# A mixer and MLP layer on one core: SiLU by ScalarE's own function in one group a step, with a new prologue and a first step of its own

## The chip, the cores and the metric

The kernel runs on one core of a Trainium2 chip. The metric is the device time of the whole program in microseconds (us), taken as the median of several runs. The engines are TensorE (PE; its weight loads are PEld), VectorE (DVE), ScalarE (ACT), GpSimd (POOL) and SyncE (SP), which issues most of the transfers.

## The reference

Sixteen sequences of 256 tokens with 128 channels go through one layer:

```
xn = layernorm(x)
s  = attn(xn)                      # RMSNorm, then a Mamba2 mixer, then a memory of 50 tokens
g  = silu(mlp(xn))                 # three +1/-1 matrices, 128 -> 512 -> 512 -> 128, relu between
out = x + s * g

# in attn: in_proj gives z (256), xBC (512), dt (4)
xBC = silu(conv4(xBC) + conv_b)    # four taps over time, each channel apart
dt  = softplus(dt + dt_bias); dA = exp(dt * -exp(A_log))
h_t = h_{t-1} * dA_t + (dt_t * x_t) B_t;  y_t = C_t h_t + D * x_t
y   = rmsnorm(y * silu(z)) @ out_w.T
# a score per token picks up to 50 tokens; every token attends to them (softmax), a gate mixes it in
s   = xn + y + gate * retrieved
```

The recurrence is computed in closed form over two blocks of 128 tokens: exp of differences of cumulative sums of dt*A (decay), times the products C B (scores), times dt*x.

## The kernel before, in words

The program is written by hand for each engine. All engines run the same loop over the sequences b = 0 to 15, one step each, with semaphores between them; the functions `step` and `last_step` of each engine list what it does in a step and in which order. An engine does its list strictly in order.

A step works on several sequences at once. Sequence b + 1 goes through the input side: TensorE transposes its normalized x (`norm_T`), ScalarE and VectorE split it into two fp16 halves (`xT_high`, `xT_low`), and TensorE multiplies it with the weights (`dt_proj`, `conv_proj` in two halves, `z_proj`). VectorE adds the taps of the convolution (`conv`, L1078, twelve instructions a step). GpSimd makes softplus of dt out of a chain of small products (`softplus`) and splits the cumulative sums in three bf16 parts (`split_cum`), which SyncE lays out anew by DMA. Sequence b goes through the mixer (`scores`, `segment`, `decay_exp`, `mixing`, `recur`, `gated`) and the first two MLP layers (`layer1`, `layer2`, `hidden_high`, `hidden_low`). Sequence b - 1 gets `layer3`, `out_proj` and its RMS (`squares`, `square_sum`, `sum_squares`, `mean_square`, `rms`, `y_out`). Sequence b - 2 picks its tokens, b - 3 computes its attention weights (`logits`, `least`, `soft_exp`, `attention`, `attention_T`, `attention_out`), and b - 4 is mixed and stored (`retrieve`, `gate_tanh`, `retrieved`, `final`). Sequence b + 2 gets its layernorm statistics (`stats`, `mean_var`, `norm`, `normed`).

What matters here:

- SiLU is built from Tanh: ScalarE writes tanh(x/2) (`conv_tanh` L771 twice a step, `z_tanh` L776), and VectorE computes (tanh + 1) * x (`conv_silu` L1092 twice a step, `z_gate` L1097). So every SiLU is twice the reference's. D is therefore halved, dt/8 is used in place of dt for the scaled x (`dt8`, L1409), and eps of the RMS is scaled.
- `xch` (x), `bc` (B and C) and `zg` (z) are the tiles that these write.
- TensorE's `sum_squares` (L478) waits for GpSimd's `sqs` (L1426), and `z_proj` (L408) for VectorE's first half of the convolution, since it writes the same PSUM bank. `retrieve` (L607) waits for ScalarE's `atT` (L864).
- The prologue comes ahead of the loop. In it the weights are transposed on TensorE, evicted by VectorE (L994, L996), and multiplied with each other (`weight_products`); GpSimd fills all constants.

## Time and profile before

| what | value |
|---|---|
| runs | 404.68, 397.08, 397.55 us |
| median | 397.55 us |
| the profiled execution | 398.32 us |
| its span | 396.6 us |
| mean granted clock of TensorE in it | 0.977 |

The profile is that of one execution. The span runs from the first to the last instruction; the execution's own time is 1.7 us longer. Times in rows are microseconds from the span's start. The rows further down name a line of the kernel, the engine, the operation and the tiles as output<-input.

### The profile page before, as it was taken

The numbers are of one execution on the slowest core, as the hardware profiler recorded it, in microseconds if no ns is written. First come the engines' busy times: TensorE is split into PE (matmuls) and PEld (weight loads), VectorE is DVE, ScalarE is ACT, GpSimd is POOL, SyncE is SP. The second block draws the span as 40 slices with busy tenths as digits, with TensorE's granted clock in tenths as the row PEclk, the third lists the DMA queues.
The fourth block names the chain that finished last, engine by engine and source line by source line (L and its number), as shares of the span: only waits on it lengthen the run. The fifth ranks groups of instructions, "written<-read, shape, count | busy, mean of one in ns | idle before, by whom it ended". The sixth has DMA issues, their size and how long they took to land.

```text
span 396.6 us, 8748 instructions
## 1 busy us (share of the span) xinstructions
PE 351.7 (89%) x2616; PEld 248.5 (63%) x2616; DVE 305.4 (77%) x839; ACT 243.0 (61%) x659; POOL 291.2 (73%) x786
## 2 busy tenths in 40 slices
PE   1367989898999999999999999999999999999995
PEld 1235665666676767676666766667676767566673
DVE  2784878697979788797969897688979696797643
ACT  2323666577767577667657676667667576655542
POOL 4975858675868879787878879686878878754463
PEclk9999999899999989999989999899999999899999
DMA  5200000000000100100010100001000000000001
GB/s 112 70 0 17 1 16 0 17 1 17 0 16 3 28 2 1 29 3 27 2 29 2 29 2 13 18 2 30 2 16 2 15 2 15 2 14 2 14 16 41
DMA packets 14759, 6.22 MB, mean 16 GB/s; under 512 B 4180, under 2 KB 14712, under 8 KB 14712
## 3 DMA queue, kind: packets, MB, share of 16 engines
q1 hardware_dynamic: 12648, 5.64, 5.1%
q8 instruction: 21, 0.34, 0.4%
q10 hardware_dynamic: 2064, 0.02, 0.3%
q14 instruction: 26, 0.21, 0.2%
HBM read 3.36 MB, written 2.10 MB: 14 GB/s over the span
## 4 chain that ended last, share of the span: by engine, by line
POOL 35%; PE 26%; DVE 18%; issue 13%; ACT 5%; DMA 1%; POOLq 0%; DVEq 0%; ACTq 0%
DVE acc L1078 6%; POOL sp L1403 3%; POOL sp L1402 3%; POOL base L1443 3%; POOL dtx L1380 2%; PE bank L607 2%; POOL fin L1459 2%; ACT h_hi L794 2%; PE bank L478 2%; DVE h_lo L1105 2%; POOL sqs L1426 2%; POOL lnw L1359 2%; POOL lt L1363 2%; POOL obuf L1463 2%; PE bank L537 2%
## 5 line engine op out<-in xcount | busy, mean ns | idle before, releaser
L1078 DVE SCALAR_TENSOR_TENSOR acc<-bank,cw,acc 128x253 f32<-128x253 f32 (+2 forms) x192 | 78.4, 471 | 0.9 <-ACT acc L765 0.9
L537 PE MATMUL bank<-h_hi,k 128*128 128x256 f16 x256 | 59.7, 274 | 0.0
L538 PE MATMUL bank<-h_lo,k 128*128 128x256 f16 x256 | 59.4, 273 | 0.0
L1105 DVE SCALAR_TENSOR_TENSOR h_lo<-bank,h_hi 128x512 f16<-128x512 f32 x64 | 44.0, 688 | 18.5 <-ACT h_hi L794 17.7
L1113 DVE TENSOR_TENSOR mix<-decay,bank 128x512 f32<-128x512 f32 x48 | 31.3, 680 | 15.4 <-ACT decay L800 15.4
L794 ACT ACTIVATE h_hi<-bank 128x512 f16<-128x512 f32 x64 | 37.8, 593 | 6.7 <-PE bank L538 4.9
L800 ACT ACTIVATE decay<-bank 128x512 f32<-128x512 f32 x48 | 29.0, 605 | 17.9 <-PE bank L453 17.9
L537 PEld LDWEIGHTS bank<-h_hi,k 128*128 128x128 f16 x256 | 25.8, 101 | 12.4 <-issue 10.2
L765 ACT ACTIVATE acc<-bank,cb_sb,cw 128x256 f32<-128x256 f32 x64 | 31.1, 575 | 1.8 <-PE bank L401 1.8
L1403 POOL TENSOR_TENSOR sp<-sp 128x8 f32<-128x8 f32 x112 | 24.4, 218 | 8.8
L1402 POOL TENSOR_TENSOR sp<-sp,nums 128x8 f32<-128x8 f32 x112 | 23.8, 213 | 8.8
L464 PE MATMUL bank<-mix,dtx 128*64 128x256 f32 x128 | 27.9, 394 | 0.0
L538 PEld LDWEIGHTS bank<-h_lo,k 128*128 128x128 f16 x256 | 25.1, 98 | 4.0
L771 ACT ACTIVATE cth<-acc 128x512 f32<-128x512 f32 x32 | 20.1, 629 | 9.4 <-DVE acc L1078 9.4
L1380 POOL TENSOR_TENSOR dtx<-xtok,dt 128x512 f32<-128x512 f32 x16 | 17.6, 1099 | 10.5 <-ACT xtok L805 6.9
L1431 POOL TENSOR_TENSOR rstd<-rt,nums 128x2 f32<-128x2 f32 x16 | 11.2, 700 | 18.9 <-DVE rt L1130 18.9
L805 ACT ACTIVATE xtok<-bank 128x512 f32<-128x512 f32 x16 | 9.6, 597 | 22.2 <-PE bank L425 22.2
L399 PE MATMUL bank<-xT_hi,wt_hi 128*128 128x256 f16 x64 | 18.6, 291 | 3.3 <-DVE raw L1058 3.3
L857 ACT ACTIVATE ex<-bank,mn 128x50 f32<-128x50 f32 x32 | 9.3, 297 | 19.1 <-DVE mn L1172 19.1
L451 PE MATMUL bank<-seg_r,seg_l 15*128 15x512 bf16 x48 | 19.5, 407 | 0.7 <-ACT decay L800 0.6
L468 PE MATMUL bank<-mix,dtx 128*64 128x128 f32 x128 | 19.5, 276 | 0.0
L525 PE MATMUL bank<-xT_hi,k 128*128 128x256 f16 x64 | 18.8, 320 | 0.0
(230 smaller groups left out, 1131.5 us busy)
## 6 DMA issues: line engine op xcount, KB each, us to landing
xall<-in_L_attn_x SPq DMA_DIRECT2D x16, 128.0 KB, 2.3
out<-obuf SPq DMA_DIRECT2D x16, 128.0 KB, 1.9
seg_r<-parts SPq DMA_DIRECT2D x48, 2.0 KB
inw_ld<-in_L_attn_in_w SPq DMA_DIRECT2D x1, 384.0 KB
k_ld<-in_L_ffn_k SPq DMA_DIRECT2D x1, 256.0 KB, 3.1
seg_l<-parts SPq DMA_DIRECT2D x16, 6.0 KB
outw_ld<-in_L_attn_out_w SPq DMA_DIRECT2D x1, 128.0 KB, 4.2
gatew_ld<-in_L_attn_gate_w SPq DMA_DIRECT2D x1, 128.0 KB, 3.9
```

Source lines behind the costliest of these rows:

```text
L464: mm(pY[i * HD:(i + 1) * HD, c * T:(c + 1) * T], dtx[:, 0, h * HD:(h + 1) * HD], mix[:, 0:2, h, :], start=True, stop=False, tile_position= ...
L537: mm(o, k1_16[:, k, m * P:(m + 1) * P], h1_hi[:, k, :], start=k == 0, stop=False)
L538: last = mm(o, k1_16[:, k, m * P:(m + 1) * P], h1_lo[:, k, :], start=False, stop=k == FB - 1)
L765: go(acc[:, c, :], src[:, i * T:(i + 1) * T], ACT.Identity, bias=cb_sb[:, c:c + 1], scale=cw[:, c, TAPS - 1:TAPS]).then_inc(S["acc_ready"], 1)
L794: go(dst[:, 2 * half:2 * half + 2, :], F[half][:, :].rearrange("p (c t) -> p c t", c=2), ACT.Relu).then_inc(S[ready], 1)
L800: go(decay[:, k, :, :], pS(b, k)[:, :].rearrange("p (h t) -> p h t", h=HEADS), ACT.Exp).then_inc(S["decay_ready"], 1)
L1078: v.scalar_tensor_tensor(acc[:, c, late:], src[:, i * T:(i + 1) * T - late], cw[:, c, k:k + 1], acc[:, c, late:], ALU.mult, ALU.add).then_ ...
L1105: v.scalar_tensor_tensor(lo[:, c, :], F[half][:, :].rearrange("p (c t) -> p c t", c=2), 0.0, hi[:, c, :], ALU.max, ALU.subtract).then_inc( ...
L1113: v.tensor_tensor(mix[:, k, :, :], decay[:, k, :, :], pG[:, k * P:(k + 1) * P].unsqueeze(1).broadcast_to([P, HEADS, P]), ALU.mult).then_in ...
L1380: g.tensor_tensor(dtx[:, :, :].rearrange("p j (h d) -> p (j h) d", h=HEADS), xtok[:, :, :].rearrange("p j (h d) -> p (j h) d", h=HEADS), d ...
L1402: link(g.tensor_tensor(sp[:, 7, :], sp[:, 7, :], num(f"atanh{t}", P, W), ALU.add))
L1403: link(g.tensor_tensor(sp[:, 7, :], sp[:, 7, :], sp[:, 6 if t else 5, :], ALU.mult))
```

## The change

It has these parts.

1. ScalarE computes every SiLU by its own function: `conv_tanh` and `z_tanh` become `conv_silu` and `z_silu` with `ACT.Silu`, and VectorE's `conv_silu` and `z_gate` are gone, as are the tiles `cth`, `zth` and `dt8`. `zg` gets a second buffer. D, dt and eps are used as they are.
2. ScalarE's order puts the three Silu with only copies between them. `soft_exp` goes from the middle of the step to its end, `attention` on VectorE goes behind `gated`, and `attention_T` and `attention_out` go into the next step.
3. At a step's start TensorE does `norm_T` ahead of `layer3`, and `dt_proj` ahead of `retrieve` and `sum_squares`. ScalarE does `xT_high` right behind `x_out`.
4. The prologue: the norm_w and dt weight rows load first in ScalarE's DMA queue; VectorE fills the constants by memset; GpSimd does two norms in a row, with a second buffer for `mv`, `lt` and `lnw`, and keeps `keep_norm` for later; the second seven weights and the products are evicted by ScalarE (`weights_out`, `products_out`); the k matrices are converted later, in pieces.
5. Step 0 gets its own list, `first_step`, on each engine. It contains the cumulative sums of sequence 0, the second weight products and the late constants.

The core of the diff:

```
@@ scalar
-            def conv_tanh(n, half):
+            def conv_silu(n, half):
                 act.wait_ge(S["conv_step"], 12 * n + 6 * half + 6)
-                act.wait_ge(S["xbc_ready"], 2 * n)
-                go(cth[:, 2 * half:2 * half + 2, :], acc[:, 2 * half:2 * half + 2, :], ACT.Tanh, scale=0.5).then_inc(S["cth_ready"], 1)
...
+                go(dst, acc[:, 2 * half:2 * half + 2, :], ACT.Silu).then_inc(S["xbc_ready"], 1)
-            def z_tanh(n):
+            def z_silu(n):
...
-                go(zth[:, :, :], pA[:, :].rearrange("p (c t) -> p c t", c=2), ACT.Tanh, scale=0.5 / WS).then_inc(S["zth_ready"], 1)
+                go(zg[:, n % 2, :, :], pA[:, :].rearrange("p (c t) -> p c t", c=2), ACT.Silu, scale=1.0 / WS).then_inc(S["zg_ready"], 1)
@@ scalar, prologue
-            conv_tanh(0, 0)
-            z_tanh(0)
-            cum_out(0)
-            conv_tanh(0, 1)
+            weights_out()
+            conv_silu(0, 0)
             normed(1)
+            z_silu(0)
+            products_out()
@@ scalar, step
-            conv_tanh(b + 1, 0)
-            z_tanh(b + 1)
+            conv_silu(b + 1, 0)
+            z_silu(b + 1)
                 cum_out(b + 1)
-                if has(b, -ATTEND):
-                    soft_exp(b - ATTEND)
                 if has(b, -PICK):
                     vectors_out(b - PICK)
-                conv_tanh(b + 1, 1)
+                conv_silu(b + 1, 1)
                 if has(b, 2):
                     normed(b + 2)
                 hidden_high(b, 1, 1)
                 if has(b, -ATTEND):
-                    attention_out(b - ATTEND)
+                    soft_exp(b - ATTEND)
@@ tensor, prologue
             conv_proj(0, 0, 1)
-            z_proj(0, 0)
             pe.wait_ge(S["weights_in"], 16 * N_W)
             transpose_weights(7, N_JOBS - 7)
-            pe.wait_ge(S["w_ev"], N_JOBS)
-            pe.wait_ge(S["consts"], N_CONSTS)
-            cum(0)
+            z_proj(0, 0)
             weight_products()
@@ vector, prologue
+            dve.wait_ge(S["small_in"], 16 * N_SMALL)
+            dt_raw(0)
             small_weights()
-            dt_raw(0)
...
             dt_recip(0)
+            conv(0, 0)
             mlp_weights()
-            conv(0, 0)
-            weights_out()
-            conv_silu(0, 0)
             conv(0, 1)
-            z_gate(0)
-            products_out()
-            conv_silu(0, 1)
+            mlp_weights_2(0)
@@ gpsimd
-                g.tensor_tensor(dt8[:, :], sp[:, 8, :], num("1/8", P, W), ALU.mult).then_inc(S["dt8_ready"], 1)
@@ gpsimd, prologue
+            early_constants()
             norm(0)
+            norm(1)
             pool.wait_ge(S["w_dve"], 2)
             pool.wait_ge(S["w_small"], 8)
             softplus(0)
-            norm(1)
+            keep_norm(0)
+            segment_constants()
             split_cum(0)
@@ sync and scalar, loads
-            w(dtw_ld[:, :], in_w[6 * P:NIN, :], "in_w_in")
-            w(nw_col[:, :], norm_w.rearrange("(p a) -> p a", a=1), "in_w_in")
+            act.dma_start(nw_col[:, :], norm_w.rearrange("(p a) -> p a", a=1)).then_inc(S["in_w_in"], 16)
+            act.dma_start(dtw_ld[:, :], in_w[6 * P:NIN, :]).then_inc(S["in_w_in"], 16)
```

The order on ScalarE across the end of a step from step 4 on, before (ex is soft_exp, h_hi the last hidden_high of a step, xtok begins the next step):

```order
L857 ACTIVATE ex,sm<-bank,mn 128x50 x2
L848 ACTIVATE m_all<-bank 128x50
L850 ACTIVATE vv_all<-bank,rm 50x256
L771 ACTIVATE cth<-acc 128x512
L751 ACTIVATE xn<-xall,lt 128x128 x2
L794 ACTIVATE h_hi<-bank 128x512
L864 ACTIVATE atT<-bank 50x256
L805 ACTIVATE xtok<-bank 128x512
L820 ACTIVATE ysq<-yg 128x512
L811 ACTIVATE gth<-bank,norms 128x128 x2
L814 ACTIVATE glin<-bank,norms 128x128 x2
L745 ACTIVATE xT_hi<-bank 128x256
```

The same place after the change:

```order
L805 ACTIVATE bc<-acc 128x512
L778 ACTIVATE xn<-xall,lt 128x128 x2
L829 ACTIVATE h_hi<-bank 128x512
L892 ACT_TABLE_LOAD
L892 ACTIVATE ex,sm<-bank,mn 128x50 x2
L840 ACTIVATE xtok<-bank 128x512
L772 ACTIVATE xT_hi<-bank 128x256
L855 ACTIVATE ysq<-yg 128x512
L846 ACTIVATE gth<-bank,norms 128x128 x2
L849 ACTIVATE glin<-bank,norms 128x128 x2
L899 ACTIVATE atT<-bank 50x256
```

ex moved from ahead of h_hi to behind it, with a load of ScalarE's function table ahead of it; xT_hi moved up; atT moved from ahead of xtok to behind glin. The other load of a step stands ahead of its first Silu, behind sT:

```order
L879 ACTIVATE sT<-bank 128x50
L805 ACT_TABLE_LOAD
L805 ACTIVATE xch<-acc 128x512
L811 ACTIVATE zg<-bank 128x512
L817 ACTIVATE parts<-bank 4x256
L818 ACTIVATE craw<-bank 4x256
```

Before, sT was followed by cth and zth with no load.

On TensorE, at the start of a step, behind layer3, before (L488 is out_proj, L376 norm_T, L607 and L609 retrieve, L478 sum_squares, L384 dt_proj):

```order
L488 MATMUL bank<-out_wT,yg 128x128
L489 MATMUL bank<-out_wT,yg 128x128
L376 MATMUL bank<-ident,xn 128x128 x2
L607 MATMUL bank<-vv_all,atT 128x256 x2
L609 MATMUL bank<-gate1T,yTall 128x128 x2
L478 MATMUL bank<-ones,sqs 128x1 x2
L384 MATMUL bank<-wt_hi,xT_hi 128x4
```

The same place after (L594 is attention_T, L382 to L384 dt_proj):

```order
L486 MATMUL bank<-out_wT,yg 128x128
L487 MATMUL bank<-out_wT,yg 128x128
L594 MATMUL bank<-ident,at 50x128 x2
L382 MATMUL bank<-wt_hi,xT_hi 128x4
L383 MATMUL bank<-wt_lo,xT_hi 128x4
L384 MATMUL bank<-wt_hi,xT_lo 128x4
L382 MATMUL bank<-wt_hi,xT_hi 128x4
L383 MATMUL bank<-wt_lo,xT_hi 128x4
L384 MATMUL bank<-wt_hi,xT_lo 128x4
L607 MATMUL bank<-vv_all,atT 128x256 x2
L609 MATMUL bank<-gate1T,yTall 128x128 x2
L476 MATMUL bank<-ones,sqs 128x1 x2
```

attention_T came in, dt_proj moved ahead of retrieve, and norm_T is gone from here, as it now precedes layer3.

## Rows read from the trace of the kernel before

**Rows 1.** Busy line of TensorE on the page: us, share of the span, instructions.

```profile
PE 351.7 (89%) x2616; PEld 248.5 (63%) x2616; DVE 305.4 (77%) x839; ACT 243.0 (61%) x659; POOL 291.2 (73%) x786
```

**Rows 2.** Stretches: from:to, length, busy us of each engine, PEclk, DMA share, GB/s.

```profile
110.80:353.90 243.10, 231.85 (x1783) 166.64 (x1783) 199.73 (x548) 164.08 (x449) 193.01 (x506) 0.97 0.04 12
```

**Rows 3.** Waits of TensorE from 110.8 to 353.9: us, times, longest.

```profile
PE bank L408 <- DVE acc L1078: 5.5, 10, 0.6
PE bank L478 <- POOL sqs L1426: 4.1, 7, 0.6
```

**Rows 4.** Timeline of ScalarE in step 9: start, duration of the group, [idle before].

```profile
222.41 0.60 ACT L805 ACTIVATE xtok<-bank 128x512 f32<-128x512 f32 x1 [1.48 <-PE bank L425]
...
224.47 0.38 ACT L745 ACTIVATE xT_hi<-bank 128x256 f16<-128x256 f32 x1
...
238.53 0.30 ACT L857 ACTIVATE ex<-bank,mn 128x50 f32<-128x50 f32 x1 [1.25 <-DVE mn L1172]
...
240.84 0.59 ACT L794 ACTIVATE h_hi<-bank 128x512 f16<-128x512 f32 x1
241.45 0.38 ACT L864 ACTIVATE atT<-bank 50x256 f32<-50x256 f32 x1
```

**Rows 5.** Timeline of TensorE in step 9 and at the start of step 10.

```profile
221.72 0.66 PE L425 MATMUL bank<-ident,xch 128*128 128x128 f32 x4
...
224.37 1.13 PE L607 MATMUL bank<-vv_all,atT 50*128 50x256 f32 x4
...
225.97 0.50 PE L478 MATMUL bank<-ones,sqs 128*128 128x1 f32 x4
...
235.03 0.28 PE L408 MATMUL bank<-xT_hi,wt_hi 128*128 128x256 f16 x1 [0.55 <-DVE acc L1078]
...
242.62 0.66 PE L425 MATMUL bank<-ident,xch 128*128 128x128 f32 x4
```

**Rows 6.** Timeline of GpSimd, from one dtx to the next.

```profile
312.54 1.03 POOL L1380 TENSOR_TENSOR dtx<-xtok,dt 128x512 f32<-128x512 f32 x1
...
334.45 1.04 POOL L1380 TENSOR_TENSOR dtx<-xtok,dt 128x512 f32<-128x512 f32 x1
```

**Rows 7.** Single lines of the kernel: duration ns min/median/max, first and last start.

```profile
L1097 DVE SCALAR_TENSOR_TENSOR zg<-zth,bank x16: 671/689/689, 29.4 to 355.5; 128x512 f32<-128x512 f32 x16
...
L1092 DVE SCALAR_TENSOR_TENSOR xch<-cth,acc x16: 673/820/1021, 26.4 to 351.1; 128x512 f32<-128x512 f32 x16
...
L771 ACT ACTIVATE cth<-acc x32: 621/630/632, 22.8 to 351.5; 128x512 f32<-128x512 f32 x32
...
L1447 POOL TENSOR_TENSOR base<-base,yall x16: 721/940/1271, 110.9 to 387.3; 128x256 f32<-128x256 f32 x16
```

**Rows 8.** Timeline of ScalarE in the prologue: its only table load, and what followed.

```profile
5.85 1.28 ACT L751 ACT_TABLE_LOAD   x1 [5.85 <-issue]
9.19 0.88 ACT L751 ACTIVATE xn<-xall,lt 128x128 f32<-128x128 f32 x2 [2.06 <-POOL lt L1367]
```

**Rows 9.** Timeline of the prologue and of step 0's start and end.

```profile
12.05 0.34 DVE L1005 TENSOR_SCALAR cw<-cw_ld 128x16 f32<-128x16 f32 x1
...
15.86 0.40 PE L399 MATMUL bank<-xT_hi,wt_hi 128*128 128x256 f16 x1 [3.28 <-DVE raw L1058]
...
20.37 2.41 DVE L1078 SCALAR_TENSOR_TENSOR acc<-bank,cw,acc 128x253 f32<-128x253 f32 x6
...
22.85 0.40 PE L408 MATMUL bank<-xT_hi,wt_hi 128*128 128x256 f16 x1 [4.24 <-DVE acc L1078]
...
24.48 0.20 POOL L1406 TENSOR_TENSOR a_sb<-sp,negA 128x8 f32<-128x8 f32 x1
...
32.60 1.11 PE L425 MATMUL bank<-ident,xch 128*128 128x128 f32 x4 [0.39 <-DVE wvv L996]
...
35.23 0.17 PE L384 MATMUL bank<-wt_hi,xT_hi 128*128 128x4 f16 x1 [1.08 <-DVE xT_lo L1052]
...
49.71 0.66 PE L425 MATMUL bank<-ident,xch 128*128 128x128 f32 x4
```

More of the change, by code:

```diff
@@ L258, in num, with steps @@
             return a.broadcast_to([p, *free])
-        def steps(step, last_step):
-            for b in range(NB - 1):
+        def steps(first_step, step, last_step):
+            first_step(0, 0, 0)
+            for b in range(1, NB - 1):
                 step(b, b % 2, b // 2)
@@ L332, in step @@
                     store(b - BLEND)
-            steps(step, step)
+            steps(step, step, step)
             for r in range(NB - BLEND, NB):
@@ L633, in step @@
                     out_proj(b - 1)
-                norm_T(b + 1)
+                if has(b, -BLEND):
+                    attention_T(b - BLEND)
+                dt_proj(b + 1, 1 - par)
                 if has(b, -BLEND):
@@ L677, in last_step @@
                 segment(b, 0)
+                attention_T(b - 4)
                 segment(b, 1)
@@ L720, in last_step @@
                 retrieve(b)
-            steps(step, last_step)
+            steps(first_step, step, last_step)
         @block.scalar
@@ L893, in step @@
                     mlp_tanh(b - 1)
-                xT_high(b + 1, 1 - par)
+                if has(b, -BLEND):
+                    attention_out(b - BLEND)
                 if has(b, -PICK):
@@ L970, in last_step @@
                 gate_tanh(b)
-            steps(step, last_step)
+            steps(first_step, step, last_step)
         @block.vector
@@ L1299, in last_step @@
                 final(b)
-            steps(step, last_step)
+            steps(first_step, step, last_step)
         @block.gpsimd
@@ L1368, in norm @@
-                link(g.tensor_tensor(lt[:, 4, :], lt[:, 2, :], num("1/2", P, TJ), ALU.pow))
+                if has(n, -2):
+                    pool.wait_ge(S["xn_ready"], TJ * (n - 1))
+                mean, var = mv[:, n % 2, :, 0], mv[:, n % 2, :, 1]
+                t, f = lt[:, n % 2, :, :], lnw[:, n % 2, :, :]
+                link(g.tensor_tensor(t[:, 0, :], var, num("eps", P, TJ), ALU.add))
+                link(g.tensor_tensor(f[:, 0, :], t[:, 0, :], num("-1/2", P, TJ), ALU.pow))
+                link(g.tensor_tensor(t[:, 1, :], var, f[:, 0, :], ALU.mult))
@@ L1468, in _, with first_step @@
             softplus(0)
-            norm(1)
+            keep_norm(0)
+            segment_constants()
             split_cum(0)
+            def first_step(b, par, half):
+                scale_x(b)
+                keep_norm(b + 1)
+                softplus(b + 1)
+                norm(b + 2)
+                keep_norm(b + 2)
+                split_cum(b + 1)
+                late_constants()
             def step(b, par, half):
-                pool.wait_ge(S["dt8_ready"], b + 1)
                 scale_x(b)
@@ L1506, in last_step @@
                 final(b - 1)
-            steps(step, last_step)
+            steps(first_step, step, last_step)
 _INS = ['x', 'norm_w', 'in_w', 'conv_w', 'conv_b', 'dt_bias', 'A_log', 'D_param', 'gnorm_w', 'out_w',
```

298 lines of the change are left out of this document (181 added, 117 removed).

## The prediction

> **What bounds the kernel now.** I read the page's busy shares first: TensorE is busy 351.7 of 396.6 us [rows 1]. Then the stretch table, cut at the start of each step (the first of the x-by-token transposes of L425): over steps 4 to 14, 243.1 us, TensorE is busy 231.85 us and idle 11.3 us [rows 2]. So in the steady part all idle time of TensorE is worth 1.0 us a step. The wait list names the two places: z_proj waits 5.5 us for the convolution on VectorE, sum_squares 4.1 us for GpSimd's sum [rows 3]. Other engines matter only through these waits.
>
> A step lasts 243.1 / 11 = 22.1 us. The granted clock has a mean of 0.97 there [rows 2], which is 0.03 x 243 = 7 us of TensorE work lost to its lower level; without that a step is about 21.5 us. It comes in two kinds. In the step that starts at 221.72 TensorE sets the pace: 242.62 - 221.72 = 20.9 us [rows 5]. In others GpSimd does, from one dtx to the next: 334.45 - 312.54 = 21.9 us [rows 6].
>
> Ahead of the steady part stands a start-up of 32.6 us before the first x-by-token and 17.1 us of step 0 (32.60 to 49.71 [rows 9]), in which TensorE mostly waits.
>
> **The change, part by part.** The sum is made against the profiled execution's own 398.32 us (span 396.6 and 1.7 around it); the median of the runs is 397.55, 0.8 lower.
>
> *VectorE's three products a step go.* zg takes 0.69 and xch 0.82 us [rows 7], and bc is made as xch is: about 2.2 us a step. VectorE has no queue there that TensorE waits for except one: its convolution before z_proj. That convolution hangs on a chain that begins at sum_squares, and the removed products lie outside it. Value for TensorE: 0 from this alone, at most the 0.5 us a step of [rows 3].
>
> *ScalarE's three Tanh become three Silu.* A Tanh of this size takes 0.63 us [rows 7]; the same elements pass, so I take no difference (bounds 0.04 us either way, as h_hi, of the same size, takes 0.59 [rows 4]).
>
> *ScalarE gets two table loads a step.* In the order after, one stands ahead of the Silu group and one ahead of the next Exp; before, the whole program has one. It takes 1.28 us [rows 8], so 15 steps x 2 x 1.28 = 38 us more on an engine with 243 busy. What a load costs beyond its own length the trace bounds only loosely: the next instruction came 2.06 us after it, but the row gives that to GpSimd [rows 8]. Bounds 0 and 2.06 us; I take 0, since the named releaser explains the gap fully. The Trainium skill (ScalarE: Activation LUTs, "What ACT_TABLE_LOAD costs") speaks against this: about 1283 ns, where the trace agrees with 1.28, and about 1380 ns of drain besides, which no row here shows. By that page each step would be 1.4 us longer than in my sum.
>
> Is a load hidden? The first is: it needs nothing new, and it takes the place of soft_exp and of its wait of 1.25 us ahead of 238.53 [rows 4]. The second is not. It stands behind the last h_hi of a step and ahead of soft_exp, xtok, xT_hi, ysq, gth, glin and atT, and TensorE's retrieve needs atT. I add it up from the start of that h_hi: 0.59 for it (240.84), 1.28 for the load, about 0.6 for two ex of 0.30 with their accumulator reads, 2.06 for xtok to glin (222.41 to 224.47), 0.38 for xT_hi, 0.38 for atT, together 5.3 [rows 4, 8], less 0.1 as neighbours overlap. So atT is there 5.2 us after the start of h_hi.
>
> *The loop that this closes.* From retrieve to sum_squares 225.97 - 224.37 = 1.60 [rows 5]; from sum_squares to z_proj, by rt, rstd, yall, decay, h_hi, h_lo, the ranks and the convolution, 235.03 - 225.97 = 9.06 [rows 5]; from z_proj to the last h_hi 240.84 - 235.03 = 5.81 [rows 4, 5]; from there to atT 5.2; 0.1 for the handover. Sum 21.8 us. Against it stands TensorE's own pace: 20.9 us is kept and could fall to 20.4 without the z_proj wait. GpSimd's pace falls from 21.9 by the dt/8 product (0.2) and by base, which was stretched from 0.72 to 0.94 while VectorE multiplied two SBUF tiles [rows 7]: 21.5. The largest of the three wins: 21.8 us, 0.3 more than the 21.5 of before. Eleven steps: +3.3 us. Bounds: 21.0, if the chain is shorter than its parts, gives -5.5; 21.8 + 2.06 gives +26.
>
> TensorE's moved work (norm_T earlier, attention_T across the step's boundary) costs nothing in sum. It takes the yg wait and some of the sqs wait off TensorE, as sum_squares now stands later; but rt is then late for GpSimd by the same time, which it has spare at 21.8. Steps 1 to 3 have no or little attention: the load stands ahead of the sp Exp there, beside TensorE's work: 0.
>
> *Start-up.* The norm_w and dt-row loads go to the head of ScalarE's DMA queue, and the constants to VectorE's memsets, but the first x^T is set by GpSimd's ten-step norm, which is unchanged: no gain by itself (bounds 0 to 1). Then the order on VectorE decides. conv_proj waited 3.28 us until 15.86 for raw, which stood behind the small weights (cw at 12.05) [rows 9]; now raw comes first, and conv_proj starts near 12.5. The small weights then end near 16, and the convolution follows at once near 16.2 in place of 20.37, since the k conversions moved behind it: -4.2. So z_proj moves from 22.85 to 18.6. TensorE's weight products wait for seven copies that are now ScalarE's (from 16 on, 0.35 each), so they run to about 22. softplus starts when the small weights are there and GpSimd has finished norm(1), near 15.8, and takes 6 us: a_sb near 22 instead of 24.48 [rows 9]. Then cum, and x-by-token at 23.4 where it was 32.60: the five VectorE copies, the gate and the second product set are no longer ahead of it. dt_proj follows at 26.2 instead of 35.23: -9.0. Step 0 keeps its VectorE chain (two convolutions, three mix, h_lo, ysum, yg; 14.5 us from dt_proj to the next x-by-token at 49.71 [rows 9]) and gains 0.4 for the k conversions and products put in: -8.6 us. Bounds: -4.2, the one shift with nothing else in its way, and -10.
>
> *Last step.* soft_exp with its load now precedes xtok: +0.5 (bounds 0 and 1.3).
>
> Sum: 398.32 - 8.6 + 3.3 + 0.5 = 393.5; on the scale of the median 392.7 us.
>
> **The rivals.** About 2% (389.6 and 405.5 us) is what a measurement of this kernel can tell from no change.
>
> A, the forecast: start-up shorter, steps slightly longer on ScalarE's chain, 392.7.
>
> B, the chain through atT is not closed, and GpSimd or TensorE sets 21.2 us: for it speaks that ScalarE waits before xtok, gate and sp in every step and can catch up; against it, that these waits lie behind the load. 398.3 - 8.6 - 3.3 - 0.8 = 385.6.
>
> C, slower: each load at the step's boundary stops ScalarE for longer than 1.28 us, up to the 2.06 us that [rows 8] leave open. It decides where it exceeds 0.5 us, as then twelve steps x 0.5 eat what A gains. At 1.0 us: 392.7 + 12 = 404.7; at 2.06: 417. The skill's drain named above would be this mechanism at 1.4 us, 409.
>
> D, the start-up gain does not arrive: ScalarE's new copies, the rows DMA or TensorE's lower clock in its first 40 us hold x-by-token back, and only the 4.2 us of z_proj remain, partly eaten in step 0: 398.
>
> **How the numbers follow.** A 0.46, B 0.22, D 0.18, C 0.14. Low end: B and 1 us, 384.5. High end: C at 1.0 us, 404.7, as 405. Outside lie the worse half of C and a few per cent of B. Faster by over 2%: B's 0.22 less a little, and the lower quarter of A: 0.32. Slower by over 2%: two thirds of C and a little: 0.12. Within: 0.56.
>
> **What would show it.** Right: 32 more table loads of 1.28 us, each followed at once by its activation; x-by-token of step 0 near 23 and of step 1 near 41; in steps 4 to 14 a wait of retrieve (L607) for atT of 0.5 to 0.9 us a step, steps of 21.8 us, no DVE time in zg, bc and xch. Wrong: idle time of ScalarE behind a load (C); no wait at L607 and steps near 21 (B); x-by-token of step 0 later than 27 (D).

## The result, and the profile after

The changed kernel takes 384.75 us (median of 4 runs, 381.14 to 388.42) where the kernel before took 397.31 beside it. The ratio is 0.962, with a 95% interval of 0.958 to 0.966: faster by about 3.8%. The forecast was 392.7 us, a gain of 4.9 where 12.6 were measured, and the time lies 0.25 us above the low end of the range. The ratio leaves out the runs that were disturbed as a whole (387.44 and 388.42 us here, 404.68 before) and stands for a gain of 15 us. The profiled execution is one of 381.14 us with a span of 379.4, and it is compared with the profiled execution of before, 398.32 and 396.6. So the two traces have 17.2 us to account for, more than the medians.

The page's busy line and clock line of the changed kernel:

```profile
PE 341.5 (90%) x2600; PEld 244.7 (64%) x2616; DVE 270.1 (71%) x803; ACT 276.0 (73%) x703; POOL 272.2 (72%) x746
...
PEclk9999999999999999999999999999999999999998
```

Against [rows 1] VectorE has lost 35 us and ScalarE has gained 33, and TensorE, whose work is nearly the same, is busy for 10 us less. That last number can't come from removed instructions. The clock line of the page says where to look: TensorE had its full clock in every slice but the last.

Cut at ScalarE's xtok, which follows the x-by-token transposes, the difference of 17.2 us splits as follows.

| stretch | before | after | difference | forecast |
|---|---|---|---|---|
| start to xtok of step 1 | 50.40 | 41.53 | -8.9 | -8.6 |
| steps 1 to 3 | 61.45 | 59.28 | -2.2 | 0 |
| steps 4 to 14 | 243.17 | 236.26 | -6.9 | +3.3 |
| xtok of step 15 to the end | 41.58 | 42.33 | +0.8 | +0.5 |

The start-up came as forecast; the steady part has the other sign. Here are the eleven steps 4 to 14 of the kernel before, from xtok to xtok (length, TensorE busy and instructions, granted clock, DMA share, GB/s). These rows are the same execution as [rows 2], cut finer:

```profile
111.85:132.79 20.94, 20.20 (x166) 1.00 0.03 8
132.79:155.65 22.86, 22.26 (x166) 0.93 0.05 13
155.65:176.89 21.24, 20.46 (x166) 1.00 0.06 15
176.89:198.81 21.92, 20.63 (x166) 1.00 0.05 14
198.81:222.41 23.60, 22.19 (x166) 0.93 0.05 13
222.41:243.31 20.90, 20.20 (x166) 1.00 0.06 15
243.31:266.64 23.33, 22.19 (x166) 0.93 0.05 13
266.64:287.94 21.30, 20.41 (x166) 1.00 0.06 15
287.94:309.86 21.92, 20.63 (x166) 1.00 0.03 8
309.86:331.75 21.89, 20.61 (x166) 1.00 0.03 8
331.75:355.02 23.27, 22.10 (x162) 0.93 0.03 8
```

and of the changed kernel:

```profile
100.81:122.27 21.46, 20.39 (x165) 1.00 0.03 8
122.27:143.73 21.46, 20.44 (x164) 1.00 0.05 14
```

Read the clock column first. Of the eleven steps of before, four have a mean clock of 0.93, each from one stretch of 3.4 us at the lower of the two levels, 1.2 GHz. Those four last 23.3 us on average.

Then read the seven others by the step ahead of each. Three follow a step with such a stretch (those that start at 155.65, 222.41 and 266.64), and they last 20.9 to 21.3 us. Three follow a step without one (176.89, 287.94, 309.86), and each of them lasts 21.9. The first, 20.94, follows a step in which GpSimd had waited 3.2 us for xtok. 21.9 is GpSimd's pace, from one dtx to the next [rows 6]: in the three steps of 21.9 GpSimd is busy for 17.86 us, and its wait for VectorE's rt is 0.94 us, the shortest of the trace. When the clock holds TensorE back, the loop through GpSimd loses less than TensorE does, so the step behind a stretch gives up to 1.0 us back. Undisturbed, the kernel before would settle at 21.9 us a step. The mean of the seven, 21.44, is too low for that, as it has the short steps behind the stretches in it.

An estimate from these rows: without any stretch, steps 4 to 14 of before would take 20.93 + 10 x 21.91 = 240.0 us, so the four stretches cost 243.2 - 240.0 = 3.1 us. After the change all eleven steps have a clock of 1.00 and last 21.48 us on average, nine of them 21.46 to 21.48. So of the 6.9 us that steps 4 to 14 have won, about 3.8 come from a settled step that is 0.45 us shorter, and about 3.1 from the stretches that are gone. No execution of the kernel before without stretches was profiled, so this split is not shown by a run. Its executions of 396.03 to 396.17 us beside e13, with a mean clock of 0.989 against 0.977 in the profiled one of 398.32, point the same way: 9.5 us less at the lower level, about three stretches, are worth 2.2 us, or 0.8 each.

One more stretch, at 74.4 us, lies in step 2 of before, and this step went from 22.11 to 20.49 us: most of the -2.2 of steps 1 to 3. Two executions of the changed kernel were profiled, this one and e5's, with mean clocks of 0.996 and 0.991. Its others have 0.971 to 0.980, so by these means 15 to 22 us at the lower level, at places that no trace shows.

Waits of TensorE in the changed kernel from 99.9 to 336 (in all, times, longest), to be read against [rows 3]:

```profile
PE bank L406 <- DVE acc L1159: 6.5, 11, 0.7
PE bank L607 <- ACT atT L899: 3.5, 11, 0.3
```

The wait for sqs is gone, as sum_squares stands later in TensorE's order. The new wait for atT is 0.33 us a step. Each of the two waits comes in every step, where before the waits for acc and for sqs came in 10 and 7 of the eleven.

ScalarE around a step's boundary, the stretch that [rows 4] show of before:

```profile
205.95 0.58 ACT L829 ACTIVATE h_hi<-bank 128x512 f16<-128x512 f32 x1
206.54 1.28 ACT L892 ACT_TABLE_LOAD   x1
207.84 0.30 ACT L892 ACTIVATE ex<-bank,mn 128x50 f32<-128x50 f32 x1
...
208.41 0.60 ACT L840 ACTIVATE xtok<-bank 128x512 f32<-128x512 f32 x1
...
210.67 0.39 ACT L899 ACTIVATE atT<-bank 50x256 f32<-50x256 f32 x1
```

TensorE and GpSimd in the same step (compare [rows 5, 6]):

```profile
211.11 1.13 PE L607 MATMUL bank<-vv_all,atT 50*128 50x256 f32 x4 [0.33 <-ACT atT L899]
212.72 0.50 PE L476 MATMUL bank<-ones,sqs 128*128 128x1 f32 x4
221.66 0.28 PE L406 MATMUL bank<-xT_hi,wt_hi 128*128 128x256 f16 x1 [0.59 <-DVE acc L1159]
```

```profile
210.27 1.04 POOL L1453 TENSOR_TENSOR dtx<-xtok,sp 128x512 f32<-128x512 f32 x1
211.27 0.72 POOL L1497 TENSOR_TENSOR sqs<-ysq 128x256 f32<-128x256 f32 x1
213.49 0.70 POOL L1502 TENSOR_TENSOR rstd<-rt,nums 128x2 f32<-128x2 f32 x1 [1.50 <-DVE rt L1192]
...
231.74 1.04 POOL L1453 TENSOR_TENSOR dtx<-xtok,sp 128x512 f32<-128x512 f32 x1
```

The load of 1.28 us at 206.54 ends at 207.82, and the Exp starts at 207.84: nothing is lost behind it. GpSimd now waits 1.50 us for rt where it waited 0.94, and it is busy for 16.86 us a step and not 17.86. So it follows the loop and no longer sets it; its own pace would be about 21.46 - 0.56 = 20.9 us, an estimate from these two waits.

The prologue after, on VectorE, TensorE and ScalarE (compare [rows 9]):

```profile
4.98 1.51 PE L354 MATMUL bank<-ident,inw_ld 128*128 128x128 f32 x6 [4.98 <-DMA inw_ld<-in_L_attn_in_w]
...
14.59 2.43 DVE L1159 SCALAR_TENSOR_TENSOR acc<-bank,cw,acc 128x253 f32<-128x253 f32 x6
...
16.97 1.28 ACT L805 ACT_TABLE_LOAD   x1
17.07 0.39 PE L406 MATMUL bank<-xT_hi,wt_hi 128*128 128x256 f16 x1 [0.47 <-DVE acc L1159]
```

TensorE's first matmul waits for the weights until 4.98, where it waited until 7.38 for norm_w; the convolution starts at 14.59 (20.37 before) and z_proj at 17.07 (22.85).

### The profile page after: what moved, and what is told of

Read it like the earlier page. It is cut to its first block, busy times and chain, and to the rows that moved or that the text cites. A ratio compares the mean times of both kernels' runs of the same rounds, so it can differ in the third digit from the quotient of the medians.

```text
span 379.4 us, 8652 instructions
## 1 busy us (share of the span) xinstructions
PE 341.5 (90%) x2600; PEld 244.7 (64%) x2616; DVE 270.1 (71%) x803; ACT 276.0 (73%) x703; POOL 272.2 (72%) x746
## 4 chain that ended last, share of the span: by engine, by line
PE 31%; ACT 26%; DVE 26%; issue 9%; POOL 6%; DVEq 0%; another core or an unknown queue 0%; ACTq 0%; POOLq 0%
DVE acc L1159 8%; PE bank L607 5%; DVE h_lo L1167 5%; ACT L892 4%; DVE beats L1215 4%; PE bank L609 3%; DVE mix L1175 3%; PE bank L535 3%; ACT h_hi L829 3%; ACT decay L835 2%; PE bank L536 2%; ACT xn L778 2%; PE bank L568 2%; PE bank L415 2%; POOL rstd L1502 2%
## 5 line engine op out<-in xcount | busy, mean ns | idle before, releaser
L462 PE MATMUL bank<-mix,dtx 128*64 128x256 f32 x128 | 26.0, 399 | 0.0
L1453 POOL TENSOR_TENSOR dtx<-xtok,sp 128x512 f32<-128x512 f32 x16 | 17.1, 1068 | 5.9 <-ACT xtok L840 5.9
L905 ACT ACTIVATE gate<-bank 128x256 f32<-128x256 f32 x16 | 6.1, 384 | 20.8 <-PE bank L609 20.8
L607 PE MATMUL bank<-vv_all,atT 50*128 50x256 f32 x64 | 18.0, 402 | 3.5 <-ACT atT L899 3.5
L805 ACT ACT_TABLE_LOAD x16 | 20.5, 1283 | 0.3
L449 PE MATMUL bank<-seg_r,seg_l 15*128 15x512 bf16 x48 | 18.5, 385 | 1.4 <-ACT decay L835 1.0
L1514 POOL TENSOR_SCALAR base<-xall,norms 128x128 f32<-128x128 f32 x32 | 18.9, 595 | 0.0
L399 PE MATMUL bank<-xT_hi,wt_lo 128*128 128x256 f16 x64 | 18.5, 289 | 0.0
```

The lines of the kernel that those rows point to most:

```text
L462: mm(pY[i * HD:(i + 1) * HD, c * T:(c + 1) * T], dtx[:, 0, h * HD:(h + 1) * HD], mix[:, 0:2, h, :], start=True, stop=False, tile_position= ...
L607: mm(pR(r)[:, j * 2 * D:(j + 1) * 2 * D], atT[:, r % 2, j * P:(j + 1) * P], vv_all[:, r, :], start=j == 0, stop=False)
```

## The experiments

Theory 1 at this point: the steady step of 21.46 us is ScalarE's loop through atT, and what was won there is the absence of the low-clock stretches. The experiments first split the change, then push on the loop, then on the clock. Their expectations were written under this theory and take the mean of all steps at the full clock for the undisturbed step.

### The SiLU part alone (e1)

The kernel before, with its old prologue, given the changed kernel's SiLUs and step orders:

```diff
-                go(cth[:, 2 * half:2 * half + 2, :], acc[:, 2 * half:2 * half + 2, :], ACT.Tanh, scale=0.5).then_inc(S["cth_ready"], 1)
+                go(dst, acc[:, 2 * half:2 * half + 2, :], ACT.Silu).then_inc(S["xbc_ready"], 1)
...
                 x_by_token(b)
+                norm_T(b + 1)
...
+                if has(b, -BLEND):
+                    attention_T(b - BLEND)
+                dt_proj(b + 1, 1 - par)
...
                     sum_squares(b - 1)
-                dt_proj(b + 1, 1 - par)
...
-                if has(b, -ATTEND):
-                    attention_T(b - ATTEND)
```

> The kernel before with the Silu part and its order in the steps alone; prologue and step 0 are those of before. Theory 1 (the new prologue and first step give 8.8 us, read from the start of the second step's xtok at 41.5 instead of 50.4 us, and the steady step is paid by ScalarE's chain through atT): 8 to 9 us slower than the changed kernel, about 390 us, x-by-token of step 0 near 32, steps 4 to 14 of 21.5 us with a wait of retrieve for atT of 0.3 us. Rival (all of the gain is the start-up, the Silu part is worth nothing or costs): 395 us or more. Rival (the Silu part carries most of it): under 387 us.

Measured: 389.14 us (388.89 to 389.73), ratio 0.981 [0.978, 0.984]. Its xtok of step 0 stands at 33.19, near the 33.75 of before, and its steps look like those of the changed kernel (xtok to xtok):

```profile
130.03:151.53 21.50, 20.56 (x166) 1.00 0.05 14
```

So the SiLU part alone is worth 8 us, and it is the part that removes the low clock: this execution has none before 385.4 us. It also has the shorter settled step, 21.49.

### The prologue alone (e2)

The changed kernel's prologue and first step, with Tanh, VectorE's three products and the step orders of before:

```diff
-                go(dst, acc[:, 2 * half:2 * half + 2, :], ACT.Silu).then_inc(S["xbc_ready"], 1)
+                go(cth[:, 2 * half:2 * half + 2, :], acc[:, 2 * half:2 * half + 2, :], ACT.Tanh, scale=0.5).then_inc(S["cth_ready"], 1)
```

> The changed kernel with SiLU by Tanh and VectorE's products as before, and the steps in the order of before; the new prologue and first step stay. Theory 1: 8 to 9 us faster than the kernel before, about 388.5 us, steps 4 to 14 as before (20.9 and 21.9 us in turn), no wait for atT at retrieve. Rival (the start-up carries all): 382 to 385 us. Rival (the start-up gain needs VectorE freed of the products): above 392 us.

Measured: 392.58 us (391.31 to 399.22), ratio 0.988 [0.984, 0.993]. xtok of step 1 stands at 41.28, so the start-up gain of 9.1 us is there at that point. By xtok of step 15 (349.55 where it was 355.02) only 5.5 are left, because this kernel has the low clock more often than the kernel before: five stretches in steps 4 to 14 and three ahead of them.

```profile
127.22:150.26 23.04, 22.26 (x166) 0.93 0.05 13
150.26:171.53 21.27, 20.47 (x166) 1.00 0.06 15
```

Most of the loss lies in steps 1 to 3 (64.7 us against 61.4), which have two of the three early stretches. In steps 4 to 14 the fifth stretch cost only 0.4 us (243.5 against 243.2): each step behind a stretch takes 21.3 us, and the one that follows a step without a stretch takes 21.95.

The two parts apart are worth 0.019 and 0.012 of the time, both together 0.038. What is missing, 0.007 or 3 us, is about what the clock took in e2; no run shows that it is the same.

### No table loads (e3)

```diff
-                go(dst, acc[:, 2 * half:2 * half + 2, :], ACT.Silu).then_inc(S["xbc_ready"], 1)
+                go(dst, acc[:, 2 * half:2 * half + 2, :], ACT.Tanh).then_inc(S["xbc_ready"], 1)
```

(and the same for z). It computes another activation than the reference, so its time is that of the changed kernel without its 32 switches.

> The changed kernel with Tanh in place of Silu in the same three instructions, so that no table has to be switched (the activation computed is another function, the work is the same). Theory 1 (the load at the step's end is on the chain that ends at retrieve): the wait for atT goes, the step falls from 21.46 to about 21.1 us, where TensorE with its wait for z_proj or GpSimd sets it; 11 steps, about 4 us less than the changed kernel, 377 us. Rival (loads are hidden): no change, 381 us. Rival (a load costs much more than its 1.28 us): 370 us or less.

Measured: 378.8 us (376.83 to 380.58), ratio 0.954 [0.948, 0.960]. The steps fell to 21.36, by 0.1 and not by the 0.3 expected, and TensorE still waits for atT:

```profile
PE bank L406 <- DVE acc L1159: 6.4, 11, 0.6
PE bank L607 <- ACT atT L899: 2.3, 10, 0.2
```

With the load gone from the boundary, xtok waits 0.75 us for TensorE's x-by-token transposes instead, and atT is hardly earlier. So the 32 added loads of 1.28 us, 41 us of ScalarE's time, cost a tenth of a microsecond a step in the steady part and 2 to 3 us in all (spans of 377.6 and 379.4 us; ratios of 0.954 and 0.962, with intervals that overlap).

### Half a microsecond more at the boundary (e4)

```diff
     hidden_high(b, 1, 1)
+    act.wait_ge(S["consts"], N_SEG)
+    go(scr[:, :, :], mask[:, :, :], ACT.Copy)
     soft_exp(b - ATTEND)
```

> The changed kernel with one more ScalarE copy (128x512, about 0.5 us) between the last h_hi of a step and the table load. Theory 1: all of it is on the chain, 11 steps x 0.5 = 5.5 us more than the changed kernel, 386.6 us, and the wait for atT at retrieve grows from 0.3 to 0.8 us. Rival (ScalarE has room there, the wait at retrieve is not what sets the step): no change.

Measured: 401.19 us (398.23 to 403.89), ratio 1.011 [1.003, 1.019]. The expected 0.5 us a step is there and is the small part of it:

```profile
101.54:123.50 21.96, 20.55 (x163) 1.00 0.03 7
123.50:147.01 23.51, 22.12 (x162) 0.93 0.05 13
...
192.48:217.17 24.69, 23.78 (x163) 0.86 0.04 12
```

```profile
PE bank L608 <- ACT atT L900: 8.6, 11, 0.8
```

An undisturbed step is 21.96, which is 0.5 more: the loop through atT is closed. The copy makes TensorE wait 0.8 us a step for atT instead of 0.33, and the low clock is back in six of the eleven steps, costing 1.5 us for a stretch of 3.4 and 2.7 for one of 6.8. Here nothing is given back, as the loop runs through TensorE itself: the four undisturbed steps behind a stretch take 21.96 and 21.97 too. Fourteen copies of 0.5 us are 7 us; by the ratios, 1.011 and 0.962, this kernel is some 19 us slower than the changed one.

### Both kernels again (e5, e6)

> The changed kernel once more, profiled again. Theory 1 (the steady steps of the changed kernel are 21.46 us because ScalarE's loop closes through atT, and most of what the loop won over the kernel before is that its TensorE shows no stretches at the lower clock): the execution with a mean clock near 0.996 shows none before the last 10 us and takes 381 to 382; an execution with a lower mean clock shows such stretches again, each lengthening its step by 1.5 to 2.4 us, so 385 to 389. Theory 2 (the clock is a mark only, the work itself got shorter by 0.6 us a step): steps of 21.46 with stretches as well as without.

> The kernel before once more, profiled again, to see whether the four stretches at the lower clock between 110 and 354 us are there in another execution. Theory 1: yes, 3 to 5 of them, steps of 21.4 to 21.5 without and 23.0 to 23.9 with one, 396 to 398 in all. Theory 2: they come and go by chance, and a run without them takes 390.

e5: 382.75 us (380.10 to 388.19), and the profiled one (380.1) has steps of 21.46 with no stretch at the lower clock from 30.2 to 375.0 us. e6: 398.28 us (397.00 to 400.21), ratio 1.002 [0.999, 1.004]; its steps again come in two kinds, 20.9 to 21.9 and 23.0 to 24.1 us, with four stretches between 110 and 355, three of 3.4 us and one of 6.8. No execution of the kernel before, in all the comparisons, came under 395.9 us. So the stretches belong to the schedule, though their places shift, and theory 2 of e6 falls. Theory 2 of e5 (the work itself got shorter) is not tested by e5, whose steps have no stretches. It is half right: in e6 again, from step 5 on, the two undisturbed steps that follow an undisturbed one take 21.91 us, and the four behind a stretch 20.9 to 21.3. The executions of e5 with a lower mean clock took 381.52 us (0.980), 383.98 (0.971) and 388.19 (0.978), where theory 1 gave them 385 to 389; they were not profiled.

### Orders that move a wait (e7, e8)

e7, atT ahead of the MLP's function on ScalarE:

```diff
     squares(b - 1)
-    mlp_tanh(b - 1)
     attention_out(b - BLEND)
+    mlp_tanh(b - 1)
```

> The changed kernel with atT copied ahead of gate_tanh's and the MLP's functions on ScalarE, so that the product that retrieves (L607) no longer waits 0.33 us a step for it. Theory 1 (this wait closes the loop of 21.46): the wait goes, the step falls to 21.1 to 21.2 and the time by 3 to 4 us to 377 to 378; what is late next is VectorE's acc (L406, 0.6 a step). Rival (GpSimd's loop through sqs and rstd is as late): the step stays at 21.4 and a wait for GpSimd's sqs shows at the sum of squares. Second rival: the clock, as with the 0.5 us of e4: stretches at the lower level, 385 or more.

Measured: 380.5 us (379.44 to 385.51), ratio 0.957 [0.953, 0.960]. The step is 21.35, a gain of 0.1 and not of 0.3: atT now waits for its own transposes on TensorE. (The profiled execution is the one of 385.51 us. Its steps 4 to 14 have the full clock; it has 17 us at the lower level behind them, from 349.1.)

```profile
ACT atT L899 <- PE bank L594: 8.7, 11, 0.9
```

e8, sum_squares ahead of retrieve on TensorE:

```diff
+    sum_squares(b - 1)
     retrieve(b - BLEND)
-    sum_squares(b - 1)
```

> The changed kernel with TensorE's sum of squares of the step before ahead of the product that retrieves. GpSimd's squares came at 212.0 in the profiled step, the retrieving product began at 211.1, so TensorE now waits 1.2 us for GpSimd and later finds atT ready. Theory 1 (ScalarE through atT is the loop, GpSimd next behind it): the wait moves from atT to sqs and the step is 20.9 to 21.5, time 376 to 382. Rival (a wait of 1 us in one piece brings the lower clock back): stretches at the lower level in most steps, 23 us a step with one, 390 to 400.

Measured: 400.16 us (395.70 to 403.24), ratio 1.002 [0.997, 1.006]. The rival's case:

```profile
100.23:121.50 21.27, 20.63 (x165) 1.00 0.03 8
121.50:147.16 25.66, 23.83 (x165) 0.87 0.04 12
147.16:168.43 21.27, 20.64 (x166) 1.00 0.05 14
...
214.89:237.34 22.45, 20.63 (x165) 1.00 0.05 14
```

```profile
PE bank L476 <- POOL sqs L1497: 8.0, 7, 1.3
```

The steps of 21.27 look 0.2 us faster than the changed kernel's, but they are no settled steps: but for the first, each follows a step with a stretch. Step 9, undisturbed behind an undisturbed one, takes 22.45 us, with a wait of 1.27 us for sqs. GpSimd's dtx of that step and the next stand at 216.75 and 239.20, again 22.45 apart, and no two in a row between 100 and 331 us are closer. So a loop through GpSimd sets this order's pace, 1.0 us above the changed kernel's. On top of it five of the eleven steps have the lower clock, four of them for 6.8 us, each of which makes a step 2.7 to 3.2 us longer than 22.45. An edit of two lines takes back the whole gain, about half of it by the pace (10 x 1.0 us) and half by the clock; this split is an estimate from the rows of one execution.

### Which part of the SiLU edit removes the low clock (e9, e10, e13, e14)

e9, the kernel before with only TensorE's dt_proj ahead of sum_squares:

```diff
-    sum_squares(b - 1)
     dt_proj(b + 1, 1 - par)
+    sum_squares(b - 1)
```

> The kernel before with one edit on TensorE alone: the dt projection of the next block (L384's product) ahead of the sum of squares of the last one (L478) instead of behind it, as it stands in the changed kernel; Tanh, the three products and the old prologue stay. Theory 1 (the low-clock stretches of the kernel before come with TensorE's two waits in a step, 0.6 us for GpSimd's sqs and 0.6 us for VectorE's acc, and the change took away the first by this order): the wait at L478 shrinks to under 0.2 us, the stretches between 110 and 354 us go, 388 to 392. Rival (the stretches come with the Tanh form, its three products on VectorE, whatever the order of TensorE): they stay, 396 to 398.

Measured: ratio 1.005 [1.001, 1.009]; one of its ten executions took 1750.81 us and is left out of the ratio. The wait for sqs comes in 7 steps as before, 0.46 us each and not 0.59, and three stretches at the lower clock stay in the steady part. The order alone doesn't do it. But the wait did not shrink to under 0.2, so that the stretches come with this wait is not refuted: all three begin 0.8 to 0.9 us after it ends. Undisturbed steps that follow one another take 21.8 to 22.1 us, GpSimd's pace again.

e10 puts three products of 128x512 a step back on VectorE, into a buffer that nobody reads:

```diff
+    again(0)
     hidden_low(b, 1, 1)
     gated(b)
+    again(1, 2)
     attention(b - ATTEND)
```

> The changed kernel with three VectorE products of 128x512 a step put back where the three stood (one ahead of the last h_lo, two behind yg), into a scratch buffer that nobody reads. The forecast put these 2.2 us a step at nothing. Theory 1 (VectorE has room but not there: xT_lo and raw come 1.4 us later and TensorE's dt projection waits for them): a new wait of 0.5 to 1.3 us a step on TensorE at the dt projection, steps of 22 and the lower clock again, 392 to 402. Rival (VectorE's room hides them, as forecast): 381 to 383, steps of 21.46.

Measured: 434.83 us (432.58 to 438.86), ratio 1.095 [1.087, 1.102]. The direction was expected, the size by no means, and the wait is not where theory 1 put it:

```profile
PE bank L595 <- DVE at L1250: 14.8, 10, 2.1
```

```profile
148.39:173.22 24.83, 23.77 (x166) 0.86 0.05 13
173.22:199.39 26.17, 23.86 (x166) 0.87 0.04 12
199.39:226.12 26.73, 23.87 (x167) 0.87 0.04 11
```

at, the attention's weights, now stand behind two products, and attention_T has TensorE idle for up to 2.1 us near the head of each step. From step 6 on each step has the lower clock, for 6.8 us or more.

e13 puts the same three products where the trace of the changed kernel shows VectorE idle:

```diff
+    again(0)
     hidden_low(b, 1, 1)
     gated(b)
...
     mlp_out(b - 1)
+    again(1)
     mean_square(b - 1)
     retrieved(b - BLEND)
+    again(2)
```

> The three VectorE products of 128x512 put back into the changed kernel, this time where its trace shows VectorE idle: one ahead of the last h_lo (2.1 us idle), one ahead of rt (1.0 us), one behind fin0 (0.7 us). Theory 1 (e10 cost 49 us because at, and with it TensorE's transposes of the attention, stood behind two products, not because of VectorE's 2.2 us as such): steps of 21.4 to 21.7, no low clock, 380 to 385: the products are worth nothing where they are covered. Rival (VectorE's extra load as such brings the waits and the low clock of the kernel before): 395 to 400.

Measured: 385.32 us (383.74 to 392.05), ratio 0.966 [0.958, 0.974]. Steps of 21.7 us and one stretch at the lower clock; steps 4 to 14 take 240.9 us, 4.6 more than in the changed kernel. GpSimd is busy for 17.55 us a step where it was 16.86, and its wait for rt is 1.03 us where it was 1.50: the products run beside GpSimd's operations and lengthen them, and its pace is close to setting the step again. So the same work on the same engine costs 1 to 3 us in one place and 50 in another (385.3 and 434.8 against 384.75, or 382.75 in e5). VectorE's load as such does not bring the low clock back as it was.

e14, the kernel before with cum ahead of z_proj, which fills the wait for acc:

```diff
+    cum(b + 1)
     z_proj(b + 1, 1 - par)
-    cum(b + 1)
```

> The kernel before with one edit: TensorE's running sum (cum) ahead of z_proj, to fill the 0.55 us a step in which z_proj waits for VectorE's acc; Tanh and all else stay. Theory 1 (the loop of the kernel before closes through that wait, and its low-clock stretches come with TensorE's waits): the wait at z_proj goes, steps of 21.1 to 21.4, fewer stretches than the four of before, 388 to 393. Rival (its pace is set by GpSimd's loop through sqs, rt and rstd): the wait moves to L478 and grows to 1 us or more, and the low clock stays or grows, 396 to 405.

Measured: ratio 1.000 [0.996, 1.004]. The wait at z_proj is gone, but others came up behind it, and the low clock stays. (The profiled execution is one of 405.69 us; the eight of 396.24 to 399.33 us have mean clocks of 0.945 to 0.989, as the kernel before has beside them.)

```profile
PE bank L594 <- DVE at L1181: 4.5, 10, 0.8
PE bank L478 <- POOL sqs L1426: 3.5, 6, 0.6
```

Theory 1 fails: the stretches did not go, and the time is that of before. The rival is right in its pace, as undisturbed steps that follow one another take 21.9 to 22.2 us, set by GpSimd; but the wait for sqs did not grow.

What the falls of the clock follow can be counted in the traces. In steps 4 to 14 of the profiled executions of before, e6, e2 and e9, TensorE waits for sqs in 26 steps, and in 16 of them the clock falls, 0.5 to 2.0 us after the wait ends. In the 18 steps without this wait it never falls. One of the waits, with the stretch beginning at 204.07:

```profile
203.28 0.60 PE L478 MATMUL bank<-ones,sqs 128*128 128x1 f32 x4 [0.59 <-POOL sqs L1426]
```

In e8, which brings the wait back at 1.27 us, it is five of seven steps with the wait and none of four without. The changed kernel and e1 have no such wait in these steps and no fall. So it is likely, though no single edit shows it, that the shorter settled step and the missing stretches have one cause: GpSimd's sum no longer arrives behind TensorE.

### Faster than both? (e11, e12)

e11 is e14's edit made in the changed kernel, e12 is that with e7's as well.

> The changed kernel with TensorE's running sum (cum, 0.75 us) ahead of z_proj (L406) instead of behind it, so that it fills the 0.59 us a step in which z_proj waits for VectorE's acc. Theory 1 (the loop of 21.46 runs through that wait as well as through atT): the wait at L406 goes, the step falls to 20.9 to 21.0, time 375 to 377, and no low clock. Rival (GpSimd's loop or atT sets the pace alone): 21.3 to 21.46, 380 to 382, with the wait moved to atT or sqs.

> Both orders together: cum ahead of z_proj on TensorE, and atT ahead of gate_tanh and the MLP's functions on ScalarE. Theory 1: steps of 20.8 to 20.9, time 374 to 376, about 1 us under e11. Rival: with both waits gone GpSimd (busy 0.77 of the step) closes its own loop through dtx and rstd, the step stays at that of e11 and a wait for sqs appears.

e11: 381.65 us (378.63 to 382.65), ratio 0.957 [0.951, 0.963]. e12: 378.87 us (378.49 to 387.05), ratio 0.952 [0.948, 0.956]. Both steps are 21.34 where 20.8 to 21.0 was expected; for e11 that is the pace and the time of its rival. The wait for acc did vanish, and small ones took its place, here in e12 (the 0.9 us came once, at the end of the window; in the steps this wait is 0.2):

```profile
PE bank L583 <- DVE mix L1176: 3.0, 11, 0.4
PE bank L486 <- DVE yg L1188: 2.9, 11, 0.9
PE bank L607 <- ACT atT L899: 2.5, 11, 0.2
```

e12 is the fastest order tried, some 1% under the changed kernel (0.961 [0.956, 0.966] in e5's runs); the intervals just touch, so this is likely and not settled.

## Why the prediction was wrong

**The start-up term held.** Forecast -8.6, measured -8.9 at xtok of step 1. Its inner steps were partly wrong and cancelled: conv_proj at 11.98 (forecast 12.5) and the convolution at 14.59 (16.2), because the small weights took 1.5 us where I had left them 3.5; x-by-token came about 1.3 us before the 23.4 of the forecast. Step 0 then gave 1.65 back, from 16.65 to 18.30, where I had allowed 0.4; this step differs between executions, 17.37 in e5, which so has -9.8 at xtok of step 1. e2 has the start-up gain alone, 9.1 us at step 1. The first load, at 16.97, delays nothing: without it (e3) xtok of step 0 stands at 23.22, here at 23.23.

**ScalarE's loads held.** The second load is on the chain and the first is not, each is 1.28 us long, and 32 of the 33 are followed within 0.02 us; the one of step 0 ahead of L783 is followed after 0.8. Rival C, the slower side, needed idle time behind every load and is refuted. The Trainium skill (ScalarE: Activation LUTs, "What ACT_TABLE_LOAD costs") puts a drain of about 1380 ns beside the load of about 1283 ns. The load is met to the nanosecond; the drain is not seen on either side of it, as h_hi ends at 206.53, the load starts at 206.54, and ex starts at 207.84. e3 prices the loads at 0.1 us a step, even less than the forecast, as xtok would else wait for TensorE.

**The loop held in kind and was 0.3 us too long.** The sum 1.60 + 9.06 + 5.81 + 5.2 + 0.1 = 21.8 reads in the changed kernel 1.61 + 8.94 + (205.95 + 21.46 - 221.66 =) 5.75 + 5.16 = 21.46: no piece more than 0.14 from what I had. These pieces add up to the step in any case; that the loop is closed is shown by e4, where 0.5 us more on it made the step 0.5 longer. The wait for atT was 0.33 against the 0.5 to 0.9 forecast. Over eleven steps the loop's 0.3 is 11 x (21.80 - 21.48) = 3.5 of the 10.2 us between +3.3 and -6.9.

**The step that failed.** "The granted clock has a mean of 0.97 there, which is 0.03 x 243 = 7 us of TensorE work lost to its lower level; without that a step is about 21.5 us", and from it "21.8 us, 0.3 more than the 21.5 of before". This baseline is wrong twice.

First, the +3.3 is 11 x (21.8 - 21.5), but it was added to a span in which a step lasts 22.1. The 0.6 us a step between 21.5 and 22.1, 6.7 us in all, stayed in the forecast time, as if the lower clock were a property of the chip that stays. It was a property of the schedule: the stretches are gone in both profiled executions of the changed kernel and in e1.

Second, 7 us of TensorE's work are not 7 us of time where another engine sets the pace. The undisturbed step of before is GpSimd's 21.9, which the forecast had read [rows 6] and then left; the 20.9 that it took for TensorE's own pace is a step behind a stretch. The stretches cost about 3.1 us, and the other 3.6 of the 6.7 are GpSimd's pace.

What the runs show in its place: a settled step went from 21.9 to 21.46 us, 0.45 shorter and not 0.3 longer, and the stretches went too. So the 10.2 us are 3.5 for the loop, 3.6 for GpSimd's pace and 3.1 for the clock, the last two by the estimate of the section on the result. No rival of the forecast had the clock in it for the steady part. B, which lay at 385.6 and so nearest to the result, had another mechanism (21.2 us a step with the chain not closed) and is refuted by e4, though e3, at 21.36 us without the loads, puts the next limit only 0.1 us below the chain. That the median lies inside the range, 0.25 us above its low end, is luck, as that end was built on B.

**VectorE's three products, "value 0".** This looked at VectorE's own queue. Their price for GpSimd was taken too small: the forecast lowered GpSimd's pace by 0.4 us a step, to 21.5, for base and dt/8. From before to after, GpSimd's busy time fell by 1.0 us a step: base from 1.16 to 0.73 us, its two fin from 1.78 to 1.46, and the dt/8 product, 0.20, is gone. e13, which puts three such products back, has it up by 0.7. Their price on TensorE's side depends on the place: 1 to 3 us for all of them in idle time (e13), 50 us where e10 put them. (They took 0.68 us in the median in e13 and 0.79 in e10, about as the three that the change removed.)

**What stays open.** It stays open why the clock falls after some of TensorE's waits and not after others. Shown is that the falls of the kernel before follow the wait for sqs, that bringing this wait back brings them back (e8), and that other waits near a step's start have them behind them too: from 0.33 to 0.8 us for atT in e4, up to 2.1 for at in e10, with the falls 1 to 3 us after them. Not shown is a single edit that removes the wait for sqs in the kernel before: e9 left most of it and e14 all of it. Nor does the size of the wait decide: 0.46 us for sqs is followed by a fall in three of seven steps of e9, 0.33 for atT in none of the changed kernel's eleven, 0.35 in one of e13's. Nor is it the evenness of the steps: those of e4 at full clock are all 21.96 us, and it has the stretches. z_proj's wait of 0.55 to 0.59 us is in both kernels, and no fall of steps 4 to 14 follows it within 10 us in the kernel before.

## What to carry to other kernels

If the clock column of a steady loop is under 1.00, treat what it costs as a term that the change can move either way, with an end of the range on each side; here it was about 3 us in favour in steps 4 to 14, and 9 to 12 us against for two small edits (e8, e4), by the same kind of estimate.

Before pricing it, sort the steps by what precedes them. A step behind a disturbed one can be shorter than the loop can hold, as another engine has caught up; only undisturbed steps that follow undisturbed ones show the pace. e8's steps of 21.27 us and the 20.9 of before are of the first kind, and their kernels settle at 22.45 and 21.9.

And what an operation costs is a matter of who stands behind it and who runs beside it: look for the reader that another engine waits for before adding or moving anything ahead of it.

## What the runs showed of the hardware

TensorE's granted clock falls to its lower level for stretches of 3.4 us or 6.8 us (once 10.2, in e10) in a tight loop that keeps it busy 95% of the time, and whether it does depends on the schedule and repeats from run to run. In the kernel before (two executions) every fall of steps 4 to 14 came 0.5 to 2.0 us after TensorE had waited 0.6 us for GpSimd. A stretch of 3.4 us made a step of before 1.0 to 1.7 us longer than its 21.9 and the next up to 1.0 shorter; in e4, whose loop runs through TensorE, it cost 1.5 us and a stretch of 6.8 us 2.7, with nothing given back.

ScalarE's load between the Silu and the Exp functions takes 1283 ns, with no gap behind it, and Tanh needs none beside Exp: the loads appear at L805 and at the next Exp alone, beside the one at the program's start, 33 in the whole program. Silu of 128x512 takes 0.63 us, as Tanh does [rows 7].

GpSimd's operations are longer while VectorE multiplies two SBUF tiles: base of 128x256 takes 1.16 us in the settled steps of before, where it begins during VectorE's product bc, and 0.73 after the change, where it does not. And three products of 128x512 a step on VectorE raised GpSimd's busy time from 16.86 to 17.55 us (e13).
